# Two attention-and-experts layers on one core: shared weights in their own buffer, biases folded into weights, and row work moved between engines

## The chip, the cores and the metric

The kernel runs on one core of a Trainium2 chip. The metric is the device time of one execution in microseconds (us). The core has TensorE (matmuls into PSUM banks), VectorE (DVE), ScalarE (ACT), GpSimd (POOL) and SyncE (SP, which here only issues DMAs). They run side by side and wait for each other on semaphores.

## The reference, cut to what matters

x is 8 sequences of 1024 tokens of 128 numbers, all float32. Two layers, each an attention without a softmax over keys and a mixture of experts:

```
x = x + attn0(ln(x))     # 16 heads of 8: q, k = exp(. - max over the head); y = q (k^T v) / (q sum k); y Wo + bo
x = x + ffn0(ln(x))      # 8 experts, top 2 by softmax gate: (a * sigmoid(b)) Wo + bo
x = x + attn1(ln(x))     # returns its own input plus z Wo: n + z Wo, n = ln(x)
                         # q, k through an rms norm per head and rotary turns; pattern = (q k^T / 8)^2, causal
x = x + ffn1(ln(x))      # a shared expert for all tokens, and top 2 of 8 more: gelu(x W1 + b1) W2 + b2
```

ln is a layer norm without weights, (x - mean) / sqrt(var + 1e-5), so that the 128 numbers of a row of ln(x) sum to zero. The projections q, k, v of both attentions and the gate of ffn1 have biases.

## The kernel before, in words

Tokens lie 128 to a tile, a token to a partition; X holds all 64 tiles in SBUF through the whole program. The five engines' instructions are written out by hand in one block for each engine, in an order that is fixed; the semaphores say what must be done before.

The program is four stages in a row.

**First attention**, in passes over the sequences (`passes`, `body`). A pass i makes the first layer norm (`norm`) of sequence i+2, the projections (`project`) of sequence i+1, the attention and its output (`attend`) of sequence i, and the routing (`route`) of sequence i-1. On VectorE, `early` and then `routing` run, and `routing` calls `beside(k)` between its small steps: the maxima and subtractions of the projections (L923, L925), the statistics of both layer norms (L893, L888), the inverse square root by Newton steps (`root`, L905 to L915, both norms in one operation of 16 columns). At the end of the pass come the rows of both norms, xn (L987) and xn2 (L997). TensorE turns the rows (L1354), projects a tile with a bias matmul (L1359, contraction 3, the bias split in three bf16 parts) and a main matmul (L1360), and makes the key-value products (L1472). ScalarE evacuates banks (L677, L685) and takes the exponential of four tiles at a time (L690). GpSimd sends the routed rows to DRAM with indirect DMAs (L598).

**First experts** (`experts(0)`): 72 jobs of 256 rows. SyncE loads rows XT and weights WT into four buffers (`load_group`), TensorE turns the rows (L1385), multiplies up (L1397) and down (L1408), GpSimd scatters the results.

**Second attention**, in steps of one tile (`stream`: `stage(lead, work)` gives each piece of work of a tile its own lead in steps). TensorE's `project` first multiplies the turned rows x1T by the identity (L1618), which puts n into the bank, and adds z Wo (L1619). VectorE adds the bank to X (L1228, `add_attention`) and normalises the rows (L1159, `normalise1`; L1283, `normalise2`); L1118 is the first Newton step of the heads' norm behind L1228, L1203 makes products of keys. GpSimd clears what is not causal (L630, `causal`, an affine selection over 128x2048), released by L1159, and then scatters the rows of the sequence before (L638).

**Second experts** (`experts(1)`): 12 jobs of the shared expert first (`natural`, `LEAD`), then 72 routed jobs, then 20 more shared ones (`TAIL`), during which VectorE adds the routed results to X (L1106). For each of the first 12 jobs and for four at the tail SyncE loads the shared weights again into WT and their bias into BT (`load_weights`, L484, L487). `pad_routed` (L460) writes padding rows behind each expert's rows; SyncE issues it behind the second group of four jobs, when the table of jobs (L413) is there.

## Time and profile before

| | |
|---|---|
| median of 3 runs | 1498.12 us (1494.58 to 1500.59) |
| the profiled execution | 1500.38 us, its span 1498.6 us |
| busy: TensorE, VectorE, ScalarE, GpSimd | 1319.3, 948.9, 724.4, 684.0 us |
| weight loads of the experts, second layer | 88 of 514.5 KB each |
| granted clock of TensorE, mean | 0.935 |

The span is the time from the first to the last instruction of the profiled execution; what lies around it is start and end of the launch. Busy times of engines overlap. The granted clock is a share of 2.4 GHz; it has two levels, 1.2 and 2.4 GHz, so a mean between them is a mixture.

### The profile page before, as it was taken

The page shows a single profiled execution, that of the slowest core. Times are in us where ns is not written, and L with a number is a line of the kernel's source. Part 1 is how long each engine was busy: PE and PEld are TensorE (multiplying, and loading weights), DVE is VectorE, ACT ScalarE, POOL GpSimd, SP SyncE. Part 2 cuts the span into 40 slices and gives each one's busy share as a digit, 9 for nine tenths or more (in the row PEclk, how much of TensorE's full clock was granted, in tenths as well). Part 3 has the DMA queues.
Part 4 walks back from the last instruction along what each step waited for, and adds up shares of the span by engine and source line. Part 5 has one row for each costly group of instructions (what it writes and reads, how often), then busy time and mean ns, then how long its engine had stood idle before and what let it go on. Part 6 is the DMA issues. An engine that isn't in the chain of part 4 may idle for free.

```text
span 1498.6 us, 41074 instructions
## 1 busy us (share of the span) xinstructions
PE 1319.3 (88%) x13792; PEld 1053.0 (70%) x13792; DVE 948.9 (63%) x3846; ACT 724.4 (48%) x2207; POOL 684.0 (46%) x615
## 2 busy tenths in 40 slices
PE   3788878687999948999999999999679999999997
PEld 1456556566999825666666666666469999999987
DVE  5777887543555558888888888888432222222278
ACT  1322222111222227887888788887434444444443
POOL 1025445674666622333555555555641555555400
PEclk9998887598999967999999999999789999999999
DMA  4001101345666610111111111110386777877776
GB/s 137 15 19 36 33 31 39 91 125 152 183 182 185 181 43 7 29 29 32 44 45 46 44 42 47 44 40 28 105 207 181 227 229 230 224 229 224 214 201 169
DMA packets 151536, 163.69 MB, mean 109 GB/s; under 512 B 20019, under 2 KB 122299, under 8 KB 151378
## 3 DMA queue, kind: packets, MB, share of 16 engines
q1 hardware_dynamic: 133970, 127.79, 31.6%
q0 software_dynamic: 17408, 33.87, 6.6%
q8 instruction: 90, 1.47, 0.4%
q14 instruction: 68, 0.56, 0.1%
HBM read 116.96 MB, written 46.70 MB: 109 GB/s over the span
## 4 chain that ended last, share of the span: by engine, by line
PE 55%; DVE 21%; issue 6%; DVEq 6%; ACT 5%; POOL 3%; DMA 2%; SPq 1%; POOLq 0%; ACTq 0%
PE bank L1397 17%; PE bank L1408 13%; PE bank L1360 5%; PE bank L1559 2%; PE bank L1385 2%; PE bank L1579 2%; POOL xs L598 2%; PE bank L1573 2%; PE bank L1354 2%; PE bank L1609 2%; PE bank L1359 1%; DVE X L1106 1%; DMA XT<-xs 1%; DVE WT L1203 1%; PE bank L1472 1%
## 5 line engine op out<-in xcount | busy, mean ns | idle before, releaser
L610 POOL DMA_INDIRECT ys<-YT,spot x288 | 283.1, 983 | 240.4 <-DVE YT L1012 160.9
L1397 PE MATMUL bank<-XC,WT 128*128 128x256 f32 x1408 | 344.0, 388 | 6.4 <-DVE XC L1045 6.3
L1397 PEld LDWEIGHTS bank<-XC,WT 128*128 128x128 f32 x1408 | 260.0, 195 | 40.0 <-DVE XC L1045 10.6
L669 ACT ACTIVATE HT<-bank,WT 128x256 f32<-128x256 f32 x416 | 174.7, 471 | 232.7 <-PE bank L1397 230.3
L630 POOL TENSOR_SCALAR_AFFINE_SELECT score<-score 128x2048 f32<-128x2048 f32 x64 | 146.3, 2286 | 265.3 <-DVE xn L1159 205.0
L1012 DVE TENSOR_TENSOR YT<-bank,BT 128x256 f32<-128x256 f32 x176 | 73.8, 419 | 243.6 <-PE bank L1408 243.3
L598 POOL DMA_INDIRECT xs<-xn,idx x128 | 123.0, 961 | 191.1 <-DVE idx L354 152.6
L1408 PEld LDWEIGHTS bank<-WT,HT 128*128 128x128 f32 x1664 | 202.7, 192 | 5.5
L1408 PE MATMUL bank<-WT,HT 128*128 128x128 f32 x1664 | 203.0, 275 | 0.0
L667 ACT ACTIVATE SG<-bank,WT 128x256 f32<-128x256 f32 x144 | 60.5, 471 | 179.6 <-PE bank L1397 179.6
L638 POOL DMA_INDIRECT xs<-xn,idx x128 | 125.9, 983 | 34.7 <-issue 31.7
L754 ACT ACTIVATE score<-bank 128x512 f32<-128x512 f32 x256 | 136.6, 684 | 4.4 <-PE bank L1559 4.3
L1360 PE MATMUL bank<-WA,xnT 128*128 128x384 f32 x256 | 133.4, 607 | 0.0
L1037 DVE SCALAR_TENSOR_TENSOR HT<-bank,WT,SG 128x256 f32<-128x256 f32 x144 | 63.0, 479 | 78.0 <-ACT SG L667 77.6
L1385 PE MATMUL bank<-K,XT 128*128 128x128 f32 x352 | 70.1, 283 | 25.7 <-DMA XT<-xs 25.3
L1045 DVE COPY XC<-bank 128x256 f32<-128x256 f32 x176 | 73.0, 416 | 27.0 <-PE bank L1385 21.9
L1559 PE MATMUL bank<-queriesT,keysT 32*128 32x512 f32 x512 | 75.6, 658 | 11.1 <-ACT xnT L725 8.5
L1408 PEld LDWEIGHTS bank<-WA,HT 128*128 128x128 f32 x576 | 75.9, 194 | 12.9 <-DVE HT L1037 6.8
L1408 PE MATMUL bank<-WA,HT 128*128 128x128 f32 x576 | 77.9, 279 | 6.4 <-DVE HT L1037 6.4
L1609 PE MATMUL bank<-qT,K 128*128 128x128 f32 x512 | 72.7, 287 | 9.6 <-ACT y L785 6.3
L1609 PEld LDWEIGHTS bank<-qT,K 128*128 128x128 f32 x512 | 65.4, 200 | 13.4 <-ACT y L785 7.5
L788 ACT ACTIVATE queriesT<-bank,K 128x128 f32<-128x128 f32 x256 | 73.5, 386 | 0.0
(230 smaller groups left out, 2350.1 us busy)
## 6 DMA issues: line engine op xcount, KB each, us to landing
WT<-w_exp SPq DMA_DIRECT2D x88, 514.5 KB, 3.4
XT<-xs SPq DMA_DIRECT2D x144, 130.0 KB, 2.7
WT<-w_exp SPq DMA_DIRECT2D x72, 258.5 KB, 2.7
got<-ys SPq DMA_DIRECT2D x64, 128.0 KB, 3.0
BT<-b_out SPq DMA_DIRECT2D x89, 64.0 KB, 3.5
ys<-YT,spot POOLq DMA_INDIRECT x288, 2.6
X<-x_in SPq DMA_DIRECT2D x8, 512.0 KB, 4.3
xs<-xn,idx POOLq DMA_INDIRECT x256, 2.3
```

What stands on the lines that cost most here:

```text
L598: g.indirect_dma_start(xs[0], bass.IndirectOffsetOnAxis(idx[:, t, c:c + 1], 0), xn2[:, t, 0:XW], None).then_inc(s(f"a0_scat{i % 2}"), 16)
L610: g.indirect_dma_start(ys[n], bass.IndirectOffsetOnAxis(spot[m][:, a_:a_ + 1], 0), YT[m][:, a_, :], None, bounds_check=2 * TOKENS - 1, oob ...
L630: g.affine_select(out=all_scores, in_=all_scores, compare_op=ALU.is_ge, fill=0.0, base=0, pattern=[[0, H], [1, P]], channel_multiplier=-1)\
L638: g.indirect_dma_start(xs[1], bass.IndirectOffsetOnAxis(idx[:, slot(i, t), c:c + 1], 0), xn2[:, slot(i, t), 0:XW], None).then_inc(s(f"a1_s ...
L669: last_ = a.activation(HT[u][:, cc, :], hp[:, c, :], ACT.Gelu_apprx_tanh, bias=bias)
L754: last = a.activation(score[:, t % 2, g, :, :].rearrange("p h c -> p (h c)"), banks[g][:, :], ACT.Square, scale=1.0 / DH)
L1360: return pe.matmul(dst, lhsT, rhs, start=False, stop=True)
L1385: last = pe.transpose(banks[u][:, P * a_:P * (a_ + 1)], XT[m][:, a_, 1:D + 1], ident)
L1397: last = pe.matmul(hp[:, c, :], WT[m][:, P * cc:P * (cc + 1)], XC[u], start=True, stop=True)
L1408: last = pe.matmul(banks[6 + u][:, D * a_:D * (a_ + 1)], HT[u][:, c, P * a_:P * (a_ + 1)], rhs, start=(c == 0), stop=(c == chunks - 1))
L1559: last = pe.matmul(banks[g][:, :], keysT[rows, :], queriesT[rows, :, :].rearrange("p h c -> p (h c)"), start=True, stop=True)
L1609: last = pe.matmul(banks[5][:, P * (d - 1):P * d], K[:, C_SHIFT + P * (d - 1):C_SHIFT + P * d], qT1[:, t % 2, :], start=True, stop=True)
```

## The change

Four edits, in one diff.

1. The shared expert's weights get a buffer of their own, WS, laid over `val` of the first attention, and BS for its bias. SyncE loads both once, during the first experts. The natural jobs read WS and BS; their loads into WT and BT fall away, and the first routed groups' weights no longer wait for earlier jobs' evacuations.
2. Biases of both q, k, v projections and of the second gate: row 127 of the turned rows is left at one (the evacuations write 127 partitions), row 127 of the weights is taken off the other rows and then replaced by the bias. The bias matmuls fall away. Setup has three more broadcast loads, two memsets and three subtractions on VectorE, and three loads of bias rows into the weights behind them.
3. In the passes of the first attention the rows of the second norm are made by ScalarE in the next pass (`rows2`), from a scale and a shift that VectorE leaves. The two square roots are separate, the statistics of the first norm stand right behind `early`, the first norm's rows lie between the steps of the second root. The exponential comes in four parts of two tiles, and TensorE waits for each.
4. In the second attention n is added to X by GpSimd (`add_rows`), between the causal selection and the scatters; TensorE's identity matmul falls away. VectorE's `normalise1` and `add_attention` have a wait for it each.

```diff
+        WS = flat(val[:, :, :])[:, 0:2 * FF + 5]
+        BS = sb("BS", [P, D])
...
+            lasts = flat(score[:, 0, 0, :, :]), flat(score[:, 0, 1, :, :]), score[:, 0, 2, 0, :]
+            for n in range(2):
+                sp.dma_start(lasts[n][:, 0:3 * D], (w_attn0, w_attn1)[n][P - 1:P, 0:3 * D]
+                             .rearrange("a f -> (a f)").partition_broadcast(P)).then_inc(s("w_in"), 16)
+            sp.dma_start(lasts[2][:, 0:E], w_gate[1][P - 1:P, :].rearrange("a f -> (a f)").partition_broadcast(P))\
+                .then_inc(s("w_in"), 16)
...
+            sp.wait_ge(s("setup_done"), 3)
+            for n in range(2):
+                first = (R_QKV0, R_QKV1)[n]
+                sp.dma_start(WA[n][P - 1:P, 0:3 * D], bias_row[:, first:first + 3 * D]).then_inc(s("w_in"), 16)
+            sp.dma_start(WG[1][P - 1:P, :], bias_row[:, R_GATE:R_GATE + E]).then_inc(s("w_in"), 16)
             for b in range(1, SEQS):
                 sp.wait_ge(s("a0_x"), 16 * b)
                 load_x(b)
...
-                wait_earlier(sp, s(f"b{n}_ysb{m % 2}"), use(i, m) - 1)
+                if n == 0 or not isinstance(i, int) or i > LEAD[n]:
+                    wait_earlier(sp, s(f"b{n}_ysb{m % 2}"), use(i, m) - 1)
...
             routed_in_place(0)
+            sp.wait_ge(s("a0_kv"), SEQS)
+            sp.dma_start(WS[:, :], w_exp1[E:E + 1, :, :].rearrange("a p f -> p (a f)")).then_inc(s("bias_in"), 16)
+            sp.dma_start(BS[:, :], b_out1[E:E + 1, :].rearrange("a d -> (a d)").partition_broadcast(P))\
+                .then_inc(s("bias_in"), 16)
...
                     load_rows(1, i, m, X1_SHARED + ROWS * (UNROLL * i + m))
-                    load_weights(1, i, m, E)
...
-                if i == TAIL:
-                    load_weights(1, i, m, E)
-                else:
+                if i > TAIL:
...
+                    def add_rows(i, t):
+
+                        need(g, s("a1_ln1"), i, t + 1)
+                        rows = flat(X[:, at(T * i + t, 1), :])
+                        g.tensor_tensor(rows, rows, xn[:, t, :], ALU.add).then_inc(s("a1_res"), 1)
...
                     stage(1, causal)
+                    stage(6, add_rows)
                     stage(-2 * T, scatter_tile)
...
-                def powers(half):
+                def powers(part):
                     if project:
-                        own = slice(4 * half, 4 * half + 4)
+                        own = slice(2 * part, 2 * part + 2)
                         a.activation(qk[:, own, :], qk[:, own, :], ACT.Exp).then_inc(s("a0_exp"), 1)
+
+                def rows2(half):
+                    if not route:
+                        return
+                    turn, own = T * ((i - 1) % 2), (i - 1) % 2
+                    if half == 0:
+                        a.wait_ge(s("a0_rs2"), i)
+                    for t in range(4 * half, 4 * half + 4):
+                        last = a.activation(xn2[:, turn + t, 1:D + 1], X[:, T * (i - 1) + t, :], ACT.Identity,
+                                            bias=shift2[:, own, t:t + 1], scale=scale2[:, own, t:t + 1])
+                    last.then_inc(s("a0_ln2"), 1)
...
+                rows2(0)
                 value(0)
                 value(1)
+                rows2(1)
...
+            v.memset(xnT[:, :], 1.0)
+            v.memset(x2T[:, :], 1.0)
...
+                v.tensor_tensor(WA[n][:, 0:3 * D], WA[n][:, 0:3 * D], lasts[n][:, 0:3 * D], ALU.subtract)
+            v.tensor_tensor(WG[1][:, :], WG[1][:, :], lasts[2][:, 0:E], ALU.subtract).then_inc(s("setup_done"), 1)
...
-                    if norm and k == 2:
-                        stats1()
-                    if norm and k == 3:
-                        moments_of(0)
-                    if (norm or attend) and k >= 11:
-                        root(k - 11)
+                    if norm and k >= 4:
+                        root(0, k - 4)
+                    if attend and k >= 11:
+                        root(T, k - 11)
...
                 early()
+                if norm:
+                    stats1()
+                    v.drain()
+                    moments_of(0)
...
                 for k in range(5, 12):
-                    if norm or attend:
-                        root(k)
+                    if norm:
+                        rows1(k - 5)
+                    if attend:
+                        root(T, k)
                         v.drain()
...
+                        need(v, s("a1_res"), i, t - T + 1)
                         v.tensor_scalar(xn[:, t, :], row(i, t), moments[:, t % 2, 0, 0:1], recs[:, 0, 0:1],
...
                         need(v, s("a1_o"), i, t + 1)
+                        need(v, s("a1_res"), i, t + 1)
...
-                    biased(banks[t % 2][:, 0:3 * D], xnT[:, P * t:P * (t + 1)], WA[0][:, 0:3 * D],
-                           R_QKV0, 3 * D).then_inc(s("a0_qkv"), 1)
+                    pe.matmul(banks[t % 2][:, 0:3 * D], xnT[:, P * t:P * (t + 1)], WA[0][:, 0:3 * D],
+                              start=True, stop=True).then_inc(s("a0_qkv"), 1)
...
-                    pe.wait_ge(s("a0_exp"), 2 * f + half + 1)
-                    pe.wait_ge(s("a0_v"), T * f + 4 * half + 4)
                     for t in range(4 * half, 4 * half + 4):
+                        if t % 2 == 0:
+                            pe.wait_ge(s("a0_exp"), 4 * f + t // 2 + 1)
+                            pe.wait_ge(s("a0_v"), T * f + t + 2)
...
-                        pe.matmul(banks[6][:, P:2 * P], x1T[:, t, :], ident, start=True, stop=False)
-                        pe.matmul(banks[6][:, P:2 * P], zT[:, :], WA[1][:, 3 * D:4 * D], start=False, stop=True)\
+                        pe.matmul(banks[6][:, P:2 * P], zT[:, :], WA[1][:, 3 * D:4 * D], start=True, stop=True)\
                             .then_inc(s("a1_o"), 1)
```

## Rows read from the trace of the kernel before

**Rows 1.** Busy us (x count) by stage: PE, PEld, DVE, ACT, POOL; clock, DMA, GB/s.

```profile
20.20:293.50 273.30, 220.20 (x1159) 147.43 (x1160) 201.97 (x946) 72.08 (x153) 102.85 (x107) 0.83 0.14 42
...
532.70:1078.90 546.20, 484.91 (x8632) 339.76 (x8632) 457.09 (x1997) 411.72 (x1490) 252.45 (x172) 0.95 0.15 39
1078.90:1498.60 419.70, 397.19 (x2704) 370.55 (x2704) 149.24 (x466) 177.50 (x419) 165.03 (x168) 0.98 0.75 213
```

**Rows 2.** Chain of waits through one pass: start us, us on the chain, what.

```profile
193.77 2.09 PE bank L1472 x8
...
198.06 0.26 PE bank L1359
...
223.52 0.95 ACT qk L690
...
224.52 2.09 PE bank L1472 x8
```

**Rows 3.** VectorE in the same pass: start us, us, what [idle before, releaser].

```profile
194.63 2.14 DVE L987 TENSOR_SCALAR xn<-X,mv,rs 128x128 f32<-128x128 f32 x8
...
196.76 2.13 DVE L997 TENSOR_SCALAR xn<-X,mv,rs 128x128 f32<-128x128 f32 x8
...
206.35 0.22 DVE L292 TENSOR_REDUCE lr<-bank 128x8 f32<-128x64 f32 x1 [1.71 <-PE bank L1522]
...
208.90 1.64 DVE L893 BATCH_NORM_STATS2 stats<-X 128x6 f32<-128x128 f32 x8
```

**Rows 4.** Timeline of one step of the second attention, GpSimd and VectorE.

```profile
788.31 2.32 POOL L630 TENSOR_SCALAR_AFFINE_SELECT score<-score 128x2048 f32<-128x2048 f32 x1 [2.87 <-DVE xn L1159]
...
790.92 0.29 DVE L1228 TENSOR_TENSOR X<-X,bank 128x128 f32<-128x128 f32 x1
...
791.13 0.19 DVE L1118 SCALAR_TENSOR_TENSOR hrec<-hsum,hrec 128x32 f32<-128x32 f32 x1
```

**Rows 5.** VectorE's waits from 583 to 1054 us: total, times, longest.

```profile
DVE X L1228 <- PE bank L1619: 9.0, 21, 1.5
DVE lg L1325 <- ACT sums_sb L725: 4.4, 6, 1.0
```

**Rows 6.** L1203 (ns min/median/max), its longest in the timeline, and GpSimd's groups.

```profile
L1203 DVE TENSOR_TENSOR WT<-qk,cyclic x64: 680/684/2487, 563.9 to 1051.8; 128x512 f32<-128x512 f32 x64
...
1045.08 2.10 POOL L630 TENSOR_SCALAR_AFFINE_SELECT score<-score 128x2048 f32<-128x2048 f32 x1 [2.79 <-ACT score L754]
1045.24 2.49 DVE L1203 TENSOR_TENSOR WT<-qk,cyclic 128x512 f32<-128x512 f32 x1
...
L587 POOL MEMSET pads<- 128x260 f32 x1 | 0.8, 796 | 0.0
L590 POOL COPY pads<-K 128x2 f32<-128x2 f32 x1 | 0.4, 442 | 1.2 <-DMA K<-consts 1.2
```

**Rows 7.** Timeline of the second experts' first groups.

```profile
1091.35 1.89 PE L1397 MATMUL bank<-XC,WT 128*128 128x256 f32 x8
...
1097.89 0.22 DVE L413 SCALAR_TENSOR_TENSOR table<-jw 1x72 int32<-1x72 f32 x1
...
1104.62 8.79 SPq L460 DMA_DIRECT2D xs<-pads  x8
...
1119.99 0.69 PE L1385 MATMUL bank<-K,XT 128*128 128x128 f32 x2 [10.04 <-DMA XT<-xs]
...
1120.47 3.62 PE L1397 MATMUL bank<-XC,WT 128*128 128x256 f32 x8
```

**Rows 8.** Chain of waits of the last 100 us, shares by line.

```profile
by line: DVE X L1106 21.6%; PE bank L1408 12.5%; PE bank L1397 11.5%; issue 8.6%; DVEq L1109 7.9%; DVE X L1019 6.4%; DVE YT L1012 5.3%; DMA XT<-xs 5.1%; DVEq L1102 4.5%; DVE XC L1045 4.0%; DMA ys<-YT,spot 3.0%; DVEq L1018 2.0%; PE bank L138
```

**Rows 9.** Timeline of the start.

```profile
12.86 1.64 DVE L893 BATCH_NORM_STATS2 stats<-X 128x6 f32<-128x128 f32 x8 [2.55 <-DMA brow<-got]
...
20.22 2.05 PE L1354 MATMUL bank<-K,xn 128*128 128x128 f32 x8 [20.22 <-DVE xn L987]
```

**Rows 10.** ScalarE, one group of instructions: busy us, mean ns, idle before.

```profile
L788 ACT ACTIVATE queriesT<-bank,K 128x128 f32<-128x128 f32 x256 | 73.5, 386 | 0.0
```

More of the change, by code:

```diff
@@ L664, in act_group @@
                                 cc = 2 * half + c
-                                bias = WT[m][:, FF + cc:FF + cc + 1]
+                                bias = (WS if natural(n, i) else WT[m])[:, FF + cc:FF + cc + 1]
                                 if n == 0:
@@ L672, in experts, with evac @@
                 every_group(a, n, act_group)
-            def evac(half, dst, wait, i, done):
+            def evac(half, dst, wait, i, done, rows=P):
                 a.wait_ge(wait, 2 * i + half + 1)
-                a.activation(dst[:, 512 * half:512 * (half + 1)], banks[2 + half][:, :], ACT.Copy).then_inc(done, 1)
+                a.activation(dst[0:rows, 512 * half:512 * (half + 1)], banks[2 + half][0:rows, :], ACT.Copy)\
+                    .then_inc(done, 1)
             def body(i, norm, project, attend, route):
@@ L715, in body @@
                 powers(0)
+                powers(1)
                 value(4)
                 evac_q(0)
-                for t in range(5, T):
-                    value(t)
-                powers(1)
+                value(5)
+                powers(2)
+                value(6)
+                value(7)
+                powers(3)
                 evac_q(1)
@@ L897, in moments_of, with root @@
                         v.bn_aggr(mv[:, t, :], stats[:, t, :])
-                own = slice(0 if norm else T, 2 * T if attend else T)
-                def root(k):
+                def root(first, k):
+                    own = slice(first, first + T)
                     r, a_, t_ = rs[:, 0, own], rs[:, 1, own], rs[:, 2, own]
@@ L995, in body @@
                     v.tensor_copy(xn2[:, turn:turn + T, 0], K[:, C_TOKEN + T * i:C_TOKEN + T * i + T])
-                    for t in tiles:
-                        last = v.tensor_scalar(xn2[:, turn + t, 1:D + 1], X[:, T * i + t, :], mv[:, T + t, 0:1],
-                                               rs[:, 0, T + t:T + t + 1], ALU.subtract, ALU.mult)
-                        if t % 4 == 3:
-                            last.then_inc(s("a0_ln2"), 1)
+                    v.scalar_tensor_tensor(shift2[:, i % 2, :], mv[:, T:2 * T, 0], -1.0, rs[:, 0, T:2 * T],
+                                           ALU.mult, ALU.mult)
+                    v.tensor_copy(scale2[:, i % 2, :], rs[:, 0, T:2 * T]).then_inc(s("a0_rs2"), 1)
                 v.drain()
@@ L1355, in transposes @@
                 last.then_inc(done, 1)
-            def biased(dst, lhsT, rhs, col, n):
-                pe.matmul(dst, ones3[:, :], brow[:, col:col + n], start=True, stop=False)
-                return pe.matmul(dst, lhsT, rhs, start=False, stop=True)
             def routing_sums(bank, col, ready, i, done):
@@ L1396, in up @@
                             cc = 2 * half + c
-                            last = pe.matmul(hp[:, c, :], WT[m][:, P * cc:P * (cc + 1)], XC[u], start=True, stop=True)
+                            last = pe.matmul(hp[:, c, :], own[:, P * cc:P * (cc + 1)], XC[u], start=True, stop=True)
                         last.then_inc(s(f"b{n}_h{u}"), 1)
@@ L1663, in gates @@
                     need(pe, s("a1_x1"), i, t + 4)
-                    biased(banks[6][:, 2 * P:2 * P + E], x2T[:, :], WG[1][:, :], R_GATE, E).then_inc(s("a1_gate"), 1)
+                    pe.matmul(banks[6][:, 2 * P:2 * P + E], x2T[:, :], WG[1][:, :], start=True, stop=True)\
+                        .then_inc(s("a1_gate"), 1)
                 stream(i, step)
```

52 lines of the change are left out of this document (32 added, 20 removed), and 4 rows, old and new, of the table S.

## The prediction

> **What bounds the kernel now.** Read the stretches by stage first [rows 1]. The program is four stages in a row: the passes of the first attention (20.2 to 293.5 us), the first experts (to 532.7), the second attention (to 1078.9), the second experts (to the end). TensorE is busy 81% of the first, 89% of the third and 95% of the fourth, so it looks like the bound everywhere; the next views say where that is true.
>
> The chain of waits through one pass [rows 2] runs through TensorE and VectorE in turn: key-value matmuls, the first projections with a bias matmul of 0.26 us each, VectorE's maxima, and at the end an exponential on ScalarE of 0.95 us before the key-value matmuls of the next pass. From 193.77 to 224.52 is 30.75 us, one pass. The granted clock in this stage is 0.83 [rows 1], so part of each pass runs at the lower of the two levels (1.2 GHz).
>
> In the second attention the waits of VectorE decide [rows 5]: over 471 us it waited 9.0 us for the output projection (L1228) and 4.4 us for the routing sums. It has 64 tiles to make in that time, so VectorE with its drains sets most steps; work taken from TensorE there can return 13.4 us at the most.
>
> In the second experts one place stands out [rows 7]: SyncE issues the pads (L460) for 8.79 us from 1104.62, the rows of the third group come behind them, and TensorE sits idle 10.04 us until 1119.99; its next eight matmuls then take 3.62 us where the usual is 1.89. At the end of this stage the chain of the last 100 us is led by VectorE's weighted sums, L1106 [rows 8].
>
> **The change part by part.** The profiled execution took 1500.4 us, a span of 1498.6 and 1.8 around it; the median of the runs is 1498.1, 0.15% less. The sum is made against 1500.4.
>
> *Second experts.* Sixteen loads of shared weights (12 ahead, 4 at the tail) and their biases leave SyncE's queue, and with them the wait for the evacuation of an earlier job. SyncE then reaches the pads not at 1104.62 but when the table is written, 1097.89 [rows 7], 6.7 us sooner; the rows behind the pads come 6.7 us sooner too. They reached TensorE 6.6 us after the eighth pad's issue, among weight loads; without those they should land 2 to 3 us sooner. That leaves 0 to 3.4 us of the 10.04, and some of the 1.73 us (3.62 less 1.89) that the slow matmuls cost. I take 10 us gained, bounds 7 (the shift alone, rounded up) and 13 (10.04, 1.73 and 1.2 for the down matmuls behind them at the same ratio). The single load of the shared copy goes into the first experts: one more weight transfer, hidden by loads that run several jobs ahead, 1 us if not. The tail is led by VectorE's sums [rows 8], so its four loads are worth nothing.
>
> *Passes of the first attention, seven whole ones.* Eight bias matmuls go. The two at the front lie on the chain, 0.26 us each [rows 2]: 0.5. Of the six others I count one, 0.3, since VectorE's maxima run beside them. The exponential is halved for the last part: 0.95 to some 0.55 (half the columns and a fixed part, an estimate), 0.4 gained. Half of the key-value matmuls (2.09 us [rows 2]) moves into TensorE's wait ahead of that exponential: 1.0. The eight row scalings of L997, 2.13 us, leave VectorE's end of pass [rows 3]; they delayed only the next pass's key-value mask, which was waiting for nothing else. That would be 2.2 us, and VectorE gives some back. The first norm's statistics (1.64 us for L893, about 0.6 behind it) now stand ahead of the routing, where VectorE waits 1.71 us for the gates [rows 3]: 0.6 late there. The square root is now made twice, 12 small operations more; they fill drains, at 0.08 us each in the half of the pass where VectorE leads: 0.5 lost. The first norm's rows, mixed with the second square root, end about as they did, so that a chain 1.4 us shorter will wait some 0.5 for them, but the moved statistics give back their slots further on, 1.0. Sum 2.2 - 0.6 - 0.5 - 0.5 + 1.0 = 1.6 us a pass, 11 us over seven; bounds 0 (VectorE keeps all) and 3 a pass, 21.
>
> ScalarE takes the eight scalings. Their nearest row is L788, an activation of the same shape with a scale read per partition, 386 ns [rows 10]: at most 3.1 us a pass, on an engine busy 72 of 273 us [rows 1]. Behind them in its queue stand the value copies and the evacuation of the transposed rows, and the gates wait for those; the gates wait for VectorE's quotients anyway, so I price it at nothing, 0.5 us a pass if that cover fails (inside the bounds).
>
> *Start.* Three broadcast loads, then a memset, three subtractions on VectorE and three more row loads come before the first pass, and the seven later loads of X wait behind them. VectorE's first statistics stand at 12.86 after 2.55 us of waiting on a round of small loads [rows 9]; TensorE starts on VectorE's rows at 20.22, so a second round hides under the first norm, and only VectorE's own lateness counts. Bounds 0 and 4 us, I take 2. The first, shorter pass has the same gains as the others and returns 2: together 0.
>
> *Second attention.* Per tile a qkv bias matmul, a gate bias and the identity matmul L1618 leave TensorE. By the waits [rows 5] this returns at most 13.4 us; I take 8, since some of the waits are for ScalarE. At the stage's two ends, where few tiles are in flight, 3 more. Against this, one GpSimd addition of 128x128 per tile. Its place is right after the selection L630, which runs 2.32 us from 788.31 and ends at 790.63 [rows 4]. VectorE's next operation with two inputs in SBUF is L1118 at 791.13, 0.50 later. What happens if GpSimd reads then is seen once: L1203 takes 684 ns in the median and 2487 at most, and that one began at 1045.24, 0.16 after a selection of 2.10 us [rows 6]. No row shows a two-input GpSimd operation. Below, a copy of two elements takes 442 ns, above, a memset of 260 elements 796 ns [rows 6]. Between far ends the addition has 256 elements to read, which is like the memset, but 128 to write, so I take 0.6. Begun 0.16 after the selection it ends 0.26 past L1118: with the ends of an instruction free of the lock, 0.13 a tile, 8 us; bounds 0 (442 ns) and 0.46 a tile, 29. VectorE's two added waits stand ahead of L1228 and L1159 and hold all that is behind on VectorE; 0.03 a tile, 2 us. Sum -8 - 3 + 8 + 2 = -1; bounds -16 (all of 13.4, and no price) and +20.
>
> The Trainium skill (SBUF — State Buffer, section Who interferes with whom) says that a VectorE instruction with two SBUF inputs contends with a GpSimd instruction that reads SBUF, and that the later one is held back whole; the 2487 ns of L1203 agree. By the figure of GPSIMD Engine Reference, section 3.1 (4497 ns for 2048 elements of a two-input addition) the addition's own loop is an estimate of 0.28 us, it would end before L1118, the stage would gain 9 us instead of 1, and the time be 1468.
>
> *Sum.* -10 (second experts) - 11 (passes) + 0 (start) - 1 (second attention) = -22, 1478 against the profiled execution and 1476 on the scale of the median.
>
> **The rivals.**
>
> A. GpSimd's addition becomes VectorE's wait. For it: the one long L1203, and that VectorE has no slack there [rows 5]. Against it: the 0.50 us that lie free after the selection [rows 4]. At 0.8 us it costs 29 instead of 8, 1497: no change. It decides the sign at (22 + 8 + 7.5) / 64 = 0.59 a tile, an addition of 0.93 us with the whole of it locked; at 1.1 us the price is 0.76 x 64 = 49, the time 1517, slower. The contention rule of the Trainium skill cited above (SBUF — State Buffer, Who interferes with whom) is this mechanism.
>
> B. TensorE's clock rises in the passes. For it: 0.83 granted [rows 1] is a third of 273 us at the lower level, and the wait ahead of the exponential becomes shorter. Against it: VectorE is busy 202 of 273 us and would soon be the bound. At 3 us more a pass, 1476 - 22 = 1454.
>
> C. The passes gain nothing, as VectorE's square roots and moved statistics eat what TensorE saves. For it: VectorE leads the end of each pass. 1476 + 11 = 1487.
>
> D. The shared weights were hidden: pads and their 8.79 us of issue [rows 7] hold the third group whatever came before, because the table is late too. Then only 2 of the 10 us come, 1484. Against it: 1097.89 is in the trace.
>
> **How the numbers follow.** Forecast 0.50 (own range 1468 to 1483), A at no change 0.11, A slower 0.06, B 0.12, C 0.13, D 0.08. About 0.5% (7.5 us) is what a measurement here can tell from no change. Faster: forecast, B, C, D, 0.83; same 0.11; slower 0.06. The range 1455 to 1490 holds the forecast, C, D and half of B, and leaves out A and the other half of B, 0.2 or a little more.
>
> **What would show it.** Right: no idle of TensorE above 4 us between the second and third group of the second experts; pads issued within a microsecond of the table; passes of about 29 us between key-value matmuls; L1118 mean longer by 0.1 to 0.2 us or a gap ahead of it, and steps of the second attention no shorter than before where the routing runs; first TensorE matmul near 22. Wrong: VectorE stalls at L1118 of half a microsecond (A), half-clock stretches gone (B), passes of 30.5 us with VectorE busy throughout (C), or the 10 us idle still there (D).

## The result, and the profile after

The changed kernel takes 1473.25 us (median of four runs, 1472.51 to 1475.28) against 1496.79 for the kernel before: a ratio of 0.9837, interval 0.9819 to 0.9855. The forecast was 1476. The total came out within 3 us, but two of the four stages did not get there by the steps that the prediction gave.

The profiled execution took 1475.28 us, a span of 1473.5. Its four stages, cut at five events (the first matmul, the first and the last up matmul of the first experts, the first up matmul of the second, the end), with the columns of [rows 1]:

```profile
21.32:279.42 258.10, 188.15 (x1100) 141.16 (x1100) 195.47 (x980) 99.07 (x234) 105.81 (x110) 0.82 0.15 47
279.42:510.60 231.18, 210.59 (x1278) 191.12 (x1279) 124.16 (x374) 59.57 (x142) 152.97 (x156) 0.96 0.60 167
510.60:1068.30 557.70, 453.27 (x8396) 317.92 (x8395) 462.75 (x2010) 416.61 (x1495) 283.38 (x242) 0.93 0.15 39
1068.30:1473.50 405.20, 393.03 (x2700) 367.87 (x2700) 147.19 (x457) 174.35 (x416) 161.31 (x164) 0.99 0.68 197
```

The borders in [rows 1] lie up to 5 us from these events. Cut at the events, the kernel before has 275.6, 233.8, 554.0 and 414.9 us; its first stage:

```profile
20.22:295.85 275.63, 221.34 (x1164) 148.15 (x1165) 203.67 (x956) 72.08 (x153) 104.59 (x109) 0.83 0.14 42
```

The differences:

| stage | predicted | measured | 
|---|---|---|
| up to the first matmul | +2 | +1.1 |
| first attention | -13 (-2 of it in the first pass) | -17.5 |
| first experts | 0 | -2.6 |
| second attention | -1 | +3.7 |
| second experts | -10 | -9.7 |
| sum | -22 | -25.0 |

Of TensorE's 221 busy us in the first stage 33 are gone, while VectorE lost 8 and ScalarE gained 27. The granted clock there is 0.82, as before (0.83).

**Second experts.** TensorE around the place of [rows 7]:

```profile
1092.55 1.95 PE L1464 MATMUL bank<-val,HT 128*128 128x128 f32 x16
1097.69 0.44 PE L1436 MATMUL bank<-K,XT 128*128 128x128 f32 x2 [3.19 <-DMA XT<-xs]
1097.96 1.89 PE L1452 MATMUL bank<-XC,val 128*128 128x256 f32 x8
```

VectorE's write of the table:

```profile
1082.29 0.22 DVE L416 SCALAR_TENSOR_TENSOR table<-jw 1x72 int32<-1x72 f32 x1
```

SyncE's queue behind it, pads and then rows:

```profile
1083.28 8.53 SPq L476 DMA_DIRECT2D xs<-pads  x8
...
1092.39 6.96 SPq L493 DMA_DIRECT2D XT<-xs  x5
```

The pads are issued 0.8 us after the table is written, where they came 6.5 us after it in [rows 7]. TensorE waits 3.19 us instead of 10.04, and the next eight matmuls take 1.89 us again instead of 3.62. In a second profiled execution of the changed kernel ("changed again" below) the place looks like this:

```profile
1094.17 0.63 PE L1436 MATMUL bank<-K,XT 128*128 128x128 f32 x2 [2.40 <-DMA XT<-xs]
1094.59 3.43 PE L1452 MATMUL bank<-XC,val 128*128 128x256 f32 x8
```

The wait is short again, but the eight matmuls are slow: their granted clock is 0.50 (1094.3 to 1097.7 us), as it was in the kernel before (1120.4 to 1124.2), where the first profile has 1.00. So the shorter wait came both times, the 1.73 us of the slow matmuls once.

**A pass of the first attention.** The chain of waits through four passes (112.84 to 228.60 us), by line:

```profile
by line: DVE xn L967 10.2%; issue 8.8%; PE bank L1501 6.7%; DVE qk L980 6.1%; DVE mx L978 5.4%; PE bank L1554 5.1%; DVE X L934 4.4%; DVE stats L943 4.0%; DVE stats L938 4.0%; PE bank L1410 3.4%; DVE mv L947 3.1%; DVE y L926 2.9%; DVE den L9
```

Pieces of the chain at the front of two passes that follow each other (start us, us, what):

```profile
127.46 0.63 PE bank L1410 x4
128.09 1.31 PE bank L1501 x4
...
155.31 1.09 PE bank L1410 x4
156.40 2.56 PE bank L1501 x4
158.95 2.87 PE bank L1554 x16
```

The chain by line through four passes of the kernel before (132.25 to 255.32 us):

```profile
by line: PE bank L1360 18.2%; PE bank L1354 10.7%; PE bank L1472 10.2%; PE bank L1462 10.1%; PE bank L1522 6.3%; DVE mx L923 5.2%; PE bank L1359 4.9%; DVE qk L925 4.9%; DVE den L872 3.3%; ACT qk L690 3.1%; issue 2.8%; DVE y L876 2.8%; PE ba
```

TensorE led the chain before. Now VectorE does: rows (L967), subtractions and maxima (L980, L978), statistics (L943). TensorE's largest piece, the projections L1501, holds 6.7%. A pass takes 28.9 us where it took 30.8: 1.8 us less, and 1.6 were forecast. The four passes are not alike: at the front of one the projections take 1.31 us, in the next, at the lower of the two levels (granted clock 0.50), 2.56.

What VectorE waits for in these passes (total us, times, longest):

```profile
DVE mx L978 <- PE bank L1501: 6.9, 8, 1.7
DVE lr L295 <- PE bank L1579: 1.7, 1, 1.7
```

The gates in the four passes of the kernel before:

```profile
DVE lr L292 <- PE bank L1522: 6.9, 4, 1.7
```

ScalarE's group of the moved scalings:

```profile
L725 ACT ACTIVATE xn<-X,shift,scale 128x128 f32<-128x128 f32 x64 | 26.0, 482 | 13.5 <-DVE scale L1053 13.5
```

The gates are waited for once in four passes (1.7 us) instead of in each. A scaling takes 482 ns on ScalarE; its nearest row before was 386 [rows 10]. As they overlap, the 64 keep ScalarE busy for 26.0 us, 3.3 a pass.

**Second attention.** One step on GpSimd, as in [rows 4]:

```profile
879.25 2.33 POOL L648 TENSOR_SCALAR_AFFINE_SELECT score<-score 128x2048 f32<-128x2048 f32 x1 [2.48 <-DVE xn L1214]
881.55 0.45 POOL L656 TENSOR_TENSOR X<-X,xn 128x128 f32<-128x128 f32 x1
882.16 0.98 POOL L662 DMA_INDIRECT xs<-xn,idx  x1 [0.15 <-issue]
```

The same step on VectorE (L1171 is L1118 of [rows 4], L1284 is L1228):

```profile
881.93 0.29 DVE L1284 TENSOR_TENSOR X<-X,bank 128x128 f32<-128x128 f32 x1
882.13 0.25 DVE L1171 SCALAR_TENSOR_TENSOR hrec<-hsum,hrec 128x32 f32<-128x32 f32 x1
```

The groups of the three operations (busy us, mean ns, idle before and what ended most of it):

```profile
L656 POOL TENSOR_TENSOR X<-X,xn 128x128 f32<-128x128 f32 x64 | 28.8, 450 | 18.9 <-DVE xn L1214 18.9
L1284 DVE TENSOR_TENSOR X<-X,bank 128x128 f32<-128x128 f32 x64 | 18.4, 288 | 13.4 <-PE bank L1675 4.9
L1171 DVE SCALAR_TENSOR_TENSOR hrec<-hsum,hrec 128x32 f32<-128x32 f32 x64 | 15.2, 237 | 0.4
```

VectorE's two in the kernel before:

```profile
L1228 DVE TENSOR_TENSOR X<-X,bank 128x128 f32<-128x128 f32 x64 | 18.4, 288 | 17.1 <-PE bank L1619 13.9 <-issue 0.2
L1118 DVE SCALAR_TENSOR_TENSOR hrec<-hsum,hrec 128x32 f32<-128x32 f32 x64 | 13.1, 205 | 0.5 <-issue 0.2
```

The addition takes 450 ns, not 600, and by the profile it is over 0.13 us before L1171 begins. L1171 still takes 250 ns in this step and 237 in the mean, where it was 205: 2.1 us over 64 tiles. The addition's reading is not what holds it. A tile with no scatter behind the addition, GpSimd and VectorE:

```profile
620.24 0.45 POOL L656 TENSOR_TENSOR X<-X,xn 128x128 f32<-128x128 f32 x1
620.82 0.18 DVE L1171 SCALAR_TENSOR_TENSOR hrec<-hsum,hrec 128x32 f32<-128x32 f32 x1
```

In all 12 such tiles L1171 takes 184 or 185 ns, although the addition ends as shortly before it, and in 8 more, where the addition still runs 0.08 to 0.13 us into it, 184 to 186. It takes 250 to 258 ns in 30 of the 32 tiles in which a scatter (L662) begins some 0.03 us behind its start. The addition pushes the scatter there: in the kernel before, most scatters were running when L1118 began (184 to 188 ns in 41 tiles), and the one that began 0.02 us behind it goes with 242. Why the start of a scatter holds L1171, no run shows.

VectorE's wait for the output projection falls from 13.9 to 4.9 us, but the idle ahead of L1284 is still 13.4: the other 8.5 us, 0.13 a tile, have no engine that was late, where it was 3.0 before.

**The start.** VectorE's first statistics stand at 14.06 (12.86 in [rows 9]), TensorE's first matmul at 21.32 (20.22). VectorE's timeline:

```profile
14.06 1.65 DVE L943 BATCH_NORM_STATS2 stats<-X 128x6 f32<-128x128 f32 x8
```

### The profile page after: what moved, and what is told of

Read it like the earlier page. It is cut to its first block, busy times and chain, and to the rows that moved or that the text cites. A ratio compares the mean times of both kernels' runs of the same rounds, so it can differ in the third digit from the quotient of the medians.

```text
span 1473.5 us, 40659 instructions
## 1 busy us (share of the span) xinstructions
PE 1245.0 (84%) x13472; PEld 1018.1 (69%) x13472; DVE 945.1 (64%) x3875; ACT 749.6 (51%) x2287; POOL 709.1 (48%) x679
## 4 chain that ended last, share of the span: by engine, by line
PE 41%; DVE 33%; DVEq 10%; issue 8%; ACT 3%; DMA 2%; SPq 2%; POOL 1%; POOLq 0%; ACTq 0%
PE bank L1452 17%; PE bank L1464 14%; DVE WT L1258 2%; PE bank L1436 2%; DVE X L1192 2%; DVE hsum L1219 2%; DVE qk L1230 2%; DVEq L1322 2%; DVE X L1159 1%; PE bank L1501 1%; DVE scaled L1241 1%; DVE xn L967 1%; DVE turned L1238 1%; DVE qk L980 1%; DVE xn L1214 1%
## 5 line engine op out<-in xcount | busy, mean ns | idle before, releaser
L1452 PE MATMUL bank<-XC,WT 128*128 128x256 f32 x1152 | 277.6, 385 | 2.9 <-DVE XC L1098 2.9
L1452 PEld LDWEIGHTS bank<-XC,WT 128*128 128x128 f32 x1152 | 210.9, 193 | 27.2 <-DVE XC L1098 3.8
L694 ACT ACTIVATE HT<-bank,WT 128x256 f32<-128x256 f32 x288 | 120.7, 470 | 148.0 <-PE bank L1452 146.2
L1065 DVE TENSOR_TENSOR YT<-bank,BT 128x256 f32<-128x256 f32 x144 | 60.5, 420 | 202.9 <-PE bank L1464 202.6
L1464 PEld LDWEIGHTS bank<-WT,HT 128*128 128x128 f32 x1152 | 139.9, 192 | 3.7
L662 POOL DMA_INDIRECT xs<-xn,idx x128 | 125.3, 979 | 34.0 <-issue 31.8
L1464 PE MATMUL bank<-WT,HT 128*128 128x128 f32 x1152 | 140.2, 275 | 0.0
L1666 PE MATMUL bank<-qT,K 128*128 128x128 f32 x512 | 78.2, 299 | 31.7 <-ACT y L829 16.2
L1616 PE MATMUL bank<-queriesT,keysT 32*128 32x512 f32 x512 | 78.7, 683 | 24.8 <-ACT xnT L769 24.1
L694 ACT ACTIVATE HT<-bank,val 128x256 f32<-128x256 f32 x128 | 53.6, 470 | 75.5 <-PE bank L1452 74.7
```

Source lines behind the costliest of these rows:

```text
L662: g.indirect_dma_start(xs[1], bass.IndirectOffsetOnAxis(idx[:, slot(i, t), c:c + 1], 0), xn2[:, slot(i, t), 0:XW], None).then_inc(s(f"a1_s ...
L694: last_ = a.activation(HT[u][:, cc, :], hp[:, c, :], ACT.Gelu_apprx_tanh, bias=bias)
L1452: last = pe.matmul(hp[:, c, :], own[:, P * cc:P * (cc + 1)], XC[u], start=True, stop=True)
L1464: last = pe.matmul(banks[6 + u][:, D * a_:D * (a_ + 1)], HT[u][:, c, P * a_:P * (a_ + 1)], rhs, start=(c == 0), stop=(c == chunks - 1))
L1616: last = pe.matmul(banks[g][:, :], keysT[rows, :], queriesT[rows, :, :].rearrange("p h c -> p (h c)"), start=True, stop=True)
L1666: last = pe.matmul(banks[5][:, P * (d - 1):P * d], K[:, C_SHIFT + P * (d - 1):C_SHIFT + P * d], qT1[:, t % 2, :], start=True, stop=True)
```

## The experiments

Eleven runs followed, two of them repetitions. Times are medians beside the kernel before in the same job (1496.3, 1496.9 and 1497.4 us). The stages of the profiled executions, in us, cut as above:

| kernel | time | ratio, interval | first attention | first experts | second attention | second experts |
|---|---|---|---|---|---|---|
| before | 1496.8 | | 275.6 | 233.8 | 554.0 | 414.9 |
| changed | 1473.3 | 0.9837 (0.9819-0.9855) | 258.1 | 231.2 | 557.7 | 405.2 |
| changed again | 1473.4 | 0.9842 (0.9828-0.9855) | 252.9 | 231.7 | 558.5 | 407.1 |
| shared weights alone, on before | 1488.4 | 0.9937 (0.9914-0.9960) | 273.0 | 235.3 | 554.4 | 406.5 |
| rows back on VectorE | 1491.0 | 0.9960 (0.9941-0.9979) | 269.0 | 236.1 | 559.0 | 404.3 |
| bias matmuls back in the passes | 1497.0 | 1.0002 (0.9987-1.0017) | 273.0 | 232.4 | 556.6 | 407.4 |
| powers in halves | 1477.4 | 0.9873 (0.9856-0.9889) | 257.6 | 234.3 | 556.7 | 404.6 |
| no GpSimd addition | 1465.6 | 0.9781 (0.9756-0.9805) | 257.4 | 232.0 | 551.4 | 403.5 |
| the same again | 1468.3 | 0.9799 (0.9776-0.9822) | 252.3 | 231.6 | 551.7 | 403.6 |
| its waits alone | 1470.0 | 0.9805 (0.9789-0.9822) | 255.2 | 235.0 | 557.6 | 407.3 |
| addition twice | 1478.1 | 0.9863 (0.9840-0.9886) | 258.2 | 231.5 | 559.2 | 406.8 |
| no addition, halves | 1472.9 | 0.9826 (0.9802-0.9850) | 261.3 | 234.0 | 553.1 | 403.5 |
| no addition, rows shared | 1478.0 | 0.9867 (0.9850-0.9884) | 264.2 | 231.8 | 553.3 | 407.1 |

The changed kernel against itself shows the scatter of one profiled execution: 5 us in the passes, under 2 elsewhere.

**Shared weights alone.** The kernel before with WS and BS, and nothing else of the change:

```diff
+        WS = flat(val[:, :, :])[:, 0:2 * FF + 5]
+        BS = sb("BS", [P, D])
...
                     load_rows(1, i, m, X1_SHARED + ROWS * (UNROLL * i + m))
-                    load_weights(1, i, m, E)
```

> The kernel before with one part of the change alone: the shared weights and their biases in buffers of their own, loaded once. Theory of the prediction (the part is worth 10 us by itself, because SyncE reaches the pads sooner): 1496.8 - 10 = 1487 us, the sixth and seventh job of the second experts 7 to 8 us apart instead of 14.2, the first experts as before. Rival (the gap of 14.2 us closed only because the stage before it ended otherwise): 1492 to 1497 us and a gap above 10 us.

1488.4 us, 7.9 less. The second experts take 8.4 us less, the other stages what they took, within 3 us. TensorE at the place of [rows 7]:

```profile
1112.35 0.47 PE L1390 MATMUL bank<-K,XT 128*128 128x128 f32 x2 [2.15 <-DMA XT<-xs]
1112.63 3.58 PE L1406 MATMUL bank<-XC,val 128*128 128x256 f32 x8
```

SyncE's pads:

```profile
1099.04 8.83 SPq L463 DMA_DIRECT2D xs<-pads  x8
```

The table is written at 1098.1 in this run; the pads follow within a microsecond and TensorE waits 2.15 us. The two jobs around the wait begin 6.1 us apart instead of 14.2. The eight matmuls behind still take 3.58 us, as in the second profile of the changed kernel. The part stands by itself, at some 8 of the 10 us that were forecast.

**Rows back on VectorE.** The scalings of the second norm and the order of statistics and roots as before; biases stay folded:

```diff
-                rows2(0)
                 value(0)
                 value(1)
-                rows2(1)
...
+                    for t in tiles:
+                        last = v.tensor_scalar(xn2[:, turn + t, 1:D + 1], X[:, T * i + t, :], mv[:, T + t, 0:1],
+                                               rs[:, 0, T + t:T + t + 1], ALU.subtract, ALU.mult)
```

> The changed kernel with the rows of the second norm, and the order of statistics and square roots in a pass, back on VectorE as they were. Theory V (VectorE leads a pass, and the eight scalings that left it are the gain of the passes): 1473.3 + 13 = 1486 us, passes of about 30.5 us. Theory T (TensorE's bias matmuls and the key-value matmuls drawn into its wait are the gain): 1473.3 + 3 = 1476 us, passes of about 29.3 us.

1491.0 us, 17.8 over the changed kernel. In its profiled execution the passes take 10.9 us more than in the first one of the changed kernel, and the first experts 4.9 more. Its first stage, with the columns of [rows 1]:

```profile
21.58:290.54 268.96, 196.52 (x1101) 142.97 (x1101) 204.58 (x956) 73.75 (x170) 104.58 (x109) 0.80 0.14 44
```

VectorE's wait for the gates over four passes (119.44 to 240.58):

```profile
DVE lr L295 <- PE bank L1577: 6.9, 4, 1.7
```

TensorE's wait at the front of these passes for the first norm's rows, here and then in the changed kernel:

```profile
PE bank L1408 <- DVE xn L966: 6.2, 4, 1.6
PE bank L1410 <- DVE xn L967: 3.4, 4, 1.1
```

The chain of waits through them, by line:

```profile
by line: PE bank L1499 12.6%; PE bank L1408 8.4%; PE bank L1552 8.1%; PE bank L1577 6.4%; issue 6.2%; DVE X L932 4.4%; DVE xn L966 4.2%; DVE mx L977 3.6%; DVE stats L941 3.3%; DVE stats L936 3.0%; DVE y L924 2.8%; DVE qk L979 2.8%; ACT qT L
```

TensorE has no more to do than in the changed kernel, yet the gates are late in every pass again, and TensorE waits longer for VectorE's rows. But its own matmuls lead the chain, and they are slower: 549 of them keep it busy for 96.8 us at a granted clock of 0.79, where the changed kernel's 550 took 89.5 at 0.85 (112.84 to 228.60 us). So a part of the 17.8 us lies in the clock; how the work moved to VectorE brings it down, no run shows.

**Bias matmuls back in the passes.** Everything else of the change stays; the weights of the first attention keep a zero in place of the folded row:

```diff
-                    pe.matmul(banks[t % 2][:, 0:3 * D], xnT[:, P * t:P * (t + 1)], WA[0][:, 0:3 * D],
-                              start=True, stop=True).then_inc(s("a0_qkv"), 1)
+                    biased(banks[t % 2][:, 0:3 * D], xnT[:, P * t:P * (t + 1)], WA[0][:, 0:3 * D],
+                           R_QKV0, 3 * D).then_inc(s("a0_qkv"), 1)
```

> The changed kernel with the eight bias matmuls of the projections back in each pass of the first attention (the weights of that attention without the folded row). Theory V (VectorE leads a pass; only the matmuls at its front lie on the chain): 1473.3 + 3 = 1476 us, passes 0.4 us longer. Theory T (TensorE's matmuls are the gain): 1473.3 + 13 = 1486 us, passes 1.6 us longer.

1497.0 us (ten runs, 1491.5 to 1500.8): 23.7 over the changed kernel, as slow as the kernel before. The profiled execution was among its fastest, and its passes take 15 us more than those of the changed kernel. Its first stage:

```profile
21.46:294.41 272.95, 217.28 (x1164) 147.79 (x1164) 195.19 (x980) 99.06 (x234) 105.79 (x110) 0.83 0.14 44
```

The chain of waits through four of its passes (119.71 to 244.48), by line:

```profile
by line: PE bank L1414 15.5%; DVE xn L965 9.5%; PE bank L1408 8.0%; issue 6.2%; DVE qk L978 5.2%; PE bank L1557 5.1%; PE bank L1413 4.5%; PE bank L1582 4.3%; PE bank L1521 4.2%; DVE mx L976 3.8%; DVE stats L936 2.9%; ACT xn L723 2.5%; DVE m
```

VectorE is as free as in the changed kernel (195.2 busy us), but the projections with their bias matmuls, L1414 and L1413, hold 20.0% of the chain, where L1501 held 6.7%. A pass takes 31.2 us, 2.3 more than in the changed kernel, at about the same clock (0.84 for 0.85): about as much as all eight bias matmuls at their 0.26 us [rows 2]. Theory V expected 3 us here and fell; theory T expected 3 us in the run before and fell too.

**Powers in halves.** Two exponentials of half the tile rows each instead of four:

```diff
-                powers(0)
-                powers(1)
+                powers(0)
                 value(4)
                 evac_q(0)
                 value(5)
-                powers(2)
                 value(6)
                 value(7)
-                powers(3)
+                powers(1)
```

> The changed kernel with the exponentials and the key-value matmuls of the first attention in two halves instead of four quarters. By the prediction's terms (0.4 for the shorter last exponential, 1.0 for the matmuls that move into the wait): 1.4 us a pass, 1473.3 + 11 = 1484 us. Rival (VectorE leads the pass to its end and the quarters lie beside it): 1473 to 1475 us, passes as they were.

1477.4 us, 4.1 over the changed kernel; the passes of its profiled execution are no longer than those of the changed kernel. The quarters are worth some 4 us, not 11. A late pass is even shorter with halves, 28.5 us (123.62 to 237.71) against 28.9; 3.1 us more stand in the first experts, where the granted clock is 0.94 instead of 0.96. So neither term of the prediction is seen where it was put.

**No GpSimd addition.** The residual returns to TensorE; since row 127 of x1T now carries ones, the matrix rebuilds the last column as minus the sum of the others:

```diff
+            v.tensor_copy(rebuild[:, 0:P - 1], K[:, 0:P - 1])
+            v.tensor_scalar(rebuild[:, P - 1:P], K[:, P - 1:P], 1.0, None, ALU.subtract)
...
-                    stage(6, add_rows)
...
+                        pe.matmul(banks[6][:, P:2 * P], x1T[:, t, :], rebuild[:, :], start=True, stop=False)
```

> The changed kernel with GpSimd's addition taken out of the second attention and the residual back on TensorE, as a matmul with a matrix that rebuilds the last column from the zero sum of rows. Theory (the addition costs VectorE 0.065 us a tile at L1171, 4 us in all, and its waits about 1; the matmul back on TensorE costs 1 to 2): 1473.3 - 3.5 = 1470 us, L1171 of the first kind back from 250 to 186 ns, steps of 7.37 us back to 7.29. Rival (TensorE's relief pays more than the addition costs): 1474 to 1477 us, the wait ahead of L1284 back from 8.6 to about 12 us over the stage.

1465.6 us, and 1468.3 in the repetition beside the changed kernel's 1473.4: faster than both kernels. The second attention falls from 557.7 to 551.4, and again from 558.5 to 551.7. VectorE's groups without the addition:

```profile
L1284 DVE TENSOR_TENSOR X<-X,bank 128x128 f32<-128x128 f32 x64 | 18.4, 288 | 10.8 <-PE bank L1676 6.2 <-issue 0.4
L1173 DVE SCALAR_TENSOR_TENSOR hrec<-hsum,hrec 128x32 f32<-128x32 f32 x64 | 13.1, 205 | 0.3
```

Of the idle ahead of L1284, 10.8 - 6.2 - 0.4 = 4.2 us have no late engine, 0.07 a tile instead of 0.13; the hold of L1173 is gone. The matmul that came back on TensorE makes VectorE wait 6.2 instead of 4.9 us, so the 6.3 us are the addition's price less what this matmul costs.

> The changed kernel without GpSimd's addition once more, beside the changed kernel: by the stages of the first run (6.3 us of the second attention) 6 to 8 us under it, 1465 to 1467 us. Rival (part of the first 7.7 us was chance): 3 to 5 us under it.

5.2 us by the medians, less than expected, and 6.8 by the stage; the fastest runs of this kernel were 1461.2 and 1461.5.

**Its waits alone.** Without the addition, but with VectorE's two waits; GpSimd raises the semaphore with a memset of two columns:

```diff
-                        g.tensor_tensor(rows, rows, xn[:, t, :], ALU.add).then_inc(s("a1_res"), 1)
+                        g.memset(spare[:, t, :], 0.0).then_inc(s("a1_res"), 1)
```

> The kernel with the residual on TensorE (no GpSimd addition) and VectorE's two added waits back, for a GpSimd memset of two columns in the addition's place. Theory L: 1465.5 to 1466.5 us, the second attention 551.4 us as without the addition, the waits about 0. Theory W: all of the 6.3 us come back, 1471.5 us, the idle ahead of L1284 0.14 us a step. If both are half, as the rows read (0.07 us of idle ahead of L1284 and 0.065 us of L1171): 1469 to 1470 us, with L1171 at 186 ns.

VectorE's groups:

```profile
L1287 DVE TENSOR_TENSOR X<-X,bank 128x128 f32<-128x128 f32 x64 | 18.4, 288 | 15.4 <-PE bank L1679 6.8 <-issue 1.2
L1174 DVE SCALAR_TENSOR_TENSOR hrec<-hsum,hrec 128x32 f32<-128x32 f32 x64 | 13.1, 204 | 0.4
```

1470.0 us, between the two (the profiled execution was the slowest of six, 1478.4). No reading of GpSimd is left, L1174 is back at 204 ns, and still the idle ahead of L1287 grows: 15.4 - 6.8 - 1.2 = 7.4 us without a late engine, 0.12 a tile. From the first to the last output addition (64 tiles) the profiles give 483.0 us without the addition, 487.6 with the waits alone and 489.5 with the addition. So the waits cost 4.6 us. The 1.9 us between the last two are near the 2.1 us at L1171, but the five profiles of kernels with that one addition differ by more among themselves (487.2 to 489.8). All of the 4.6 us arise ahead of L1287; VectorE's `normalise1` has the other wait, and in 60 of 64 tiles no idle ahead of it, with the wait or without.

**Addition twice.** One more addition a tile, into a spare buffer:

```diff
+                        g.tensor_tensor(spare[:, t, :], xn[:, t, :], xn[:, t, :], ALU.add)
                         g.tensor_tensor(rows, rows, xn[:, t, :], ALU.add).then_inc(s("a1_res"), 1)
```

> The changed kernel with GpSimd's addition made twice a tile, the first time into a spare buffer that nobody reads; all waits as they were. Theory L (the addition ends beside L1171 and its reading holds that instruction): the second one ends 0.45 us later, L1171 is held 0.3 to 0.45 us a tile, 64 tiles, 1473 + 19 to 29 = 1492 to 1502 us, steps of 7.7 us and more. Theory W (what the addition costs is VectorE's two added waits, not the reading): 1473 to 1476 us, steps of 7.37 us as with one.

The added group on GpSimd:

```profile
L657 POOL TENSOR_TENSOR spare<-xn 128x128 f32<-128x128 f32 x64 | 25.2, 394 | 17.5 <-DVE xn L1216 17.5
```

VectorE's group behind it:

```profile
L1173 DVE SCALAR_TENSOR_TENSOR hrec<-hsum,hrec 128x32 f32<-128x32 f32 x64 | 19.6, 307 | 0.4
```

One step, GpSimd's second addition and VectorE:

```profile
860.46 0.45 POOL L658 TENSOR_TENSOR X<-X,xn 128x128 f32<-128x128 f32 x1
860.67 0.28 DVE L1173 SCALAR_TENSOR_TENSOR hrec<-hsum,hrec 128x32 f32<-128x32 f32 x1
```

1478.1 us, 4.9 over one addition, and the second attention 1.5 longer (0.7 against the second profile). Now the reading does hold L1173: in 44 tiles the addition runs 0.22 to 0.24 us into it and it takes 272 to 289 ns, in seven it runs 0.43 to 0.44 us into it and it takes 482 to 491. Each time it ends 0.05 us behind the addition. An addition that ends 0.12 us into it leaves it at 184 ns. In the mean it takes 307 ns, 0.10 over its 205. That is a quarter to a third of the 0.3 to 0.45 that theory L expected. Theory W expected up to 1476, and misses that by 2.

**Rows shared.** Without the addition, and with the first norm's rows 4 to 7 on ScalarE:

```diff
+                    a.wait_ge(s("a0_rs1"), g2 + 1)
+                    for t in range(4, T):
+                        last = a.activation(xn[:, t, :], X[:, T * g2 + t, :], ACT.Identity,
+                                            bias=shift1[:, t:t + 1], scale=rs[:, 0, t:t + 1])
```

> The kernel with the residual on TensorE (1465.5 us) and, beside that, the last four rows of the first norm on ScalarE, so that VectorE makes four rows in one go and then its square roots. If VectorE's end of pass still sets the pass: 1 to 1.5 us a pass, eight passes, 1454 to 1458 us. If TensorE's chain takes over as soon as VectorE is shorter: 1464 to 1467 us.

1478.0 us, 12.5 slower than without. Waits over four passes (126.54 to 244.79):

```profile
DVE mx L988 <- PE bank L1510: 15.2, 8, 3.5
PE bank L1419 <- ACT xn L771: 5.8, 4, 1.5
```

TensorE's transposes wait 1.5 us in each pass for ScalarE's rows, and VectorE waits 15.2 us for the projections, where the changed kernel's waited 6.9. The granted clock of the first attention is 0.79 here and 0.82 without the edit, so a part is the clock's. Both expectations were too good.

**Changed again, and no addition with halves.**

> The changed kernel once more, as the foot of the two beside it on the same chip: 1472 to 1475 us.

> Without GpSimd's addition, and with exponentials and key-value matmuls in halves: does the quartering matter? By the passes of the run in halves (195.1 us from the first to the last of eight, against 196.2): 1 us under the kernel in quarters, 1464 to 1465 us. By the time of that run (4 us over): 1469 us.

1473.4 and 1472.9 us. The halves cost 4.6 us beside the kernel in quarters, the 4.1 us of the first run again. The first stage of the changed kernel, in this second profile:

```profile
21.43:274.33 252.90, 183.65 (x1100) 138.43 (x1100) 195.17 (x980) 98.90 (x234) 105.78 (x110) 0.85 0.16 48
```

At a granted clock of 0.85 instead of 0.82 it is 5.2 us shorter with the same work. As a microsecond at the lower level counts 0.5, the time there is 2 x 0.18 x 258.1 = 93 us in the first profile and 2 x 0.15 x 252.9 = 76 in the second: each of the 17 us costs 0.3.

## Why the prediction came out as it did

**Second experts: right, in mechanism and nearly in size.** -10 was forecast, -9.7 and -7.8 measured in two profiles, -8.4 with that part alone. The term of 1.73 us for the slow matmuls came in one profile of the changed kernel and not in the other. Rival D is excluded by the pads' 0.8 us behind the table and the short wait.

**Passes: right in sign, wrong in how it was added up.** -13 was forecast, -17.5 and -22.7 measured in two profiles; that a late pass lost 1.8 us where 1.6 were forecast is luck. The step that failed is "of the six others I count one": the bias matmuls were priced at 0.8 us a pass, 6 in all, and giving them back costs 2.3 us a pass, 15 us in the profile and 23.7 in the time. The scalings were priced at nothing on the chain ("they delayed only the next pass's key-value mask"), the new order of statistics and roots at a loss, and giving both back costs 17.8. Neither is a term of a sum. In the kernel with both as before (shared weights alone) the time is 1488.4, with only the biases folded 1491.0, with only the rows moved 1497.0, with both 1473.3; the last three also carry the second attention of the changed kernel, 2 to 5 us to their disadvantage, and the quarters, some 4 to their advantage. So each alone brings little or nothing, and both together 15 us. The passes of the profiles agree: 30.8 us before, 30.3 with only the biases folded, 31.2 with only the rows moved, 28.9 with both. That the bias matmuls count in full when VectorE is free is shown: TensorE's projections then lead the pass. Why the folded biases bring so little while the rows are on VectorE is in part open: the gates and the front of TensorE's work come late in every pass, but TensorE also ran at a lower clock there. By the 0.3 us that a microsecond at the lower level costs (above), the 0.80 against 0.82 of the stage are some 4 of its 10.9 us, an estimate. The prediction had read both engines in the chain of one pass, and a sum of single terms can't hold that. The quartered exponentials and the key-value matmuls in the wait, 1.4 us a pass in the prediction, are worth 4 us in all.

**Start: right.** +1.1 for +2.

**First experts: not foreseen, and in part open.** They fell by 2.6 us where 0 was forecast. The three kernels with the rows on VectorE have 233.8 to 236.1 us there; of those with the rows on ScalarE seven have 231.2 to 232.4 and three 234.0 to 235.0, the three with halves or with the waits alone. The two sets differ in TensorE's clock: by its records the seven spent 14 to 18 us of this stage at the lower level, the other six, the kernel before among them, 20 to 26. No run tells what part of the change does that.

**Second attention: wrong in two terms, of opposite sign.** The relief of TensorE, 8 and 3 us at the ends, was oversized. Without the addition the stage is 2.6 us shorter than before, 2.4 of them ahead of the first output addition; from there to the last one it takes 483.0 us, against 483.5. VectorE's waits for the projection had been read as time to be had [rows 5]. The idle ahead of that addition did fall, from 17.1 to 10.8 us, but VectorE's time without work between the first and the last output addition only from 66.9 to 65.2: most of the gain was lost to other short waits. The price of the addition was 10 us (8 for the lock, 2 for the waits); 6.3 to 6.8 were measured, less what the identity matmul's leaving gave back. The waits are 4.6 of it, so the term "0.03 a tile" should have been 0.07. The lock as the prediction had it, the addition reading while L1118 runs, cost nothing at 450 ns; the 2.1 us at L1171 go with the scatters that the addition pushes back. The two errors left +3.7 for -1, inside the bounds of -16 and +20.

**The rivals.** A did not come: the addition was over before it could hold L1171. The rule of the Trainium skill (SBUF — State Buffer, section Who interferes with whom), that the later of the two is held back whole, agrees with the trace where a reading does run on: with the addition made twice L1173 ends 0.05 us behind it, whether that is 0.23 or 0.44 us into L1173. By its figure of GPSIMD Engine Reference, section 3.1, the prediction had an estimate of 0.28 us and 1468; the trace has 450 ns. B did not come: the clock of the passes stayed (0.82 and 0.85 in two profiles, 0.83 before). C fell with the passes, D with the pads.

## What to carry to other kernels

Where the chain of a stage changes hands between two engines, a relief of one alone may bring nothing and of both a lot: price the two together, and try each alone before dropping either. A second semaphore wait on an instruction of the engine that sets the step was paid here in every step, though it was always satisfied; a first wait on an instruction that had none cost nothing. And an engine with time to spare can still be the dearer place: a matmul that keeps TensorE busy for 0.39 us a tile (25.0 us over 64) was cheaper than an addition of 0.45 us on GpSimd, which is busy for half of the stage.

## What the runs showed of the hardware

- A second, always satisfied wait ahead of a VectorE instruction costs 0.07 us: the idle ahead of L1284 is 0.14 us in 60 of 64 tiles with two waits and 0.07 in 47 of 64 with one; the semaphore had been raised steps before. The traces of the two kernels with the waits have a semaphore instruction of 21 ns by itself ahead of each of the 64, those of the kernel before and of the one without the addition have none. The Trainium skill (Perfetto Trace Analysis, section Identifying Dependency Chains) says that an instruction that waits for several engines may get an instruction for the further wait put ahead of it; the trace agrees.
- A GpSimd addition of two 128x128 inputs takes 450 ns, and 394 where both inputs are one tile.
- A VectorE instruction with two inputs in SBUF (L1173) that a GpSimd instruction with inputs in SBUF runs into ends 0.05 us behind that instruction, if it would not end later anyway: 280 and 485 ns behind additions, 1458 behind a causal selection, 184 undisturbed.
- The start of an indirect DMA on GpSimd 0.03 us behind the start of such an instruction goes with 255 ns instead of 184 (30 of 32 tiles, and 32 of 32 in the second profile).
- The same kernel ran its passes at 0.82 and at 0.85 of full clock in two executions, 5.2 us apart.
